# The recurrent step's chain on VectorE: gate transpose in two parts, two waits moved, sigmoid of f by itself

## The chip, the core and the metric

The kernel runs on one core of a Trainium2 chip. The metric is the device time of one execution in microseconds (us). The engines are TensorE (PE for its matmuls, PEld for its weight loads), VectorE (DVE), ScalarE (ACT), GpSimd (POOL) and SyncE (SP). Each runs its own instruction stream in order, and they wait for each other on semaphores.

## The reference

Four layers with residuals over x of shape (2, 2048, 512). The first two work on all tokens at once. The last two are LSTMs over the 2048 time steps, with 512 hidden units and a batch of 2:

```python
def step(carry, xp_t):
    prev_h, prev_c = carry
    h_bar = xp_t + prev_h @ Wh
    i, f, o = sigmoid of three quarters of h_bar
    g = tanh of the last quarter
    next_c = f * prev_c + i * g
    next_h = o * jnp.tanh(next_c)
...
x = x + _L0_cond_ref(...)
x = x + _L1_cond_ref(...)
x = x + _L2_cond_ref(x, cond_1024, ...)    # LSTM, 2048 steps
x = x + _L3_cond_ref(x, cond_1024, ...)    # LSTM, 2048 steps, on the output of L2
```

## The kernel before

The two LSTM layers, called L2 and L3 in the code, run side by side. L3 follows L2 by `LAG` = 25 steps, so that the first 25 steps of L2 and the last 25 of L3 have no partner. A chunk is 16 steps (`CH`); chunks 0 to 3 are written out, then a loop of 40 chunks runs three times, and the last ones are written out again. All engines take the steps in the same order: L2's step, L3's step, L2's next.

One step of one layer ("layer step"; there are 4096) is this. `matmuls` (L80) does 48 matmuls of 128x512 in bf16 (weights and state are split into three bf16 parts), in groups of four that stand in different columns of the array and run together. They leave the gates of the step in the PSUM bank `gates[l]`, and the last one raises the semaphore `mm`. Behind them PE does a small piece of the next chunks' input projection (`project`, L874, 8 matmul instructions), while both layers run.

The rest of the step, from `mm` until the new state is written, is called the chain here. It runs on DVE and ACT:

- DVE transposes the bank into `gates_t` (L1053, 512 columns: 16 blocks of 32, four each for i, f, g and o). ACT has copied the input's projection `xp` beside it earlier (L941, semaphore `xp`).
- DVE sums the three parts and `xp` for i, f, g (L1058, semaphore `pre`) and for o (L1059, `pre_o`).
- ACT: sigmoid of i and f in one instruction (L945, `if`), tanh of g (L947, `g`), sigmoid of o (L949).
- DVE: f*c (L1062, `fc`), then a scan that makes the new c of it, i and g (L1067, `c`).
- ACT: tanh of c (L951, `tanh`).
- DVE: o*tanh(c) (L1076, `h`), and two subtractions that split the new state into three bf16 parts (L1080 and L1083; the last raises `r2`).
- PE's next weight load of that layer (PEld L80) waits for `r2`; POOL adds the residual (L982, semaphore `res`) behind `r2`.

Between the scan and o*tanh(c), DVE has in every fourth layer step another transpose of 128x128 from PSUM (`turn_quarter`, L1022). Where a step has no partner, PE fills the time with matmuls nobody reads (`keep_warm`, L884).

An instruction carries one semaphore wait itself; where the code puts two in front of an instruction, the first is carried and the second becomes a wait instruction of its own ahead of it, which DVE's sequencer handles (DVEq in a trace).

Of the kernel before, what the change touches and what calls it, by code (L numbers as in the profile page):

```python
# [28 lines left out]
ALU = mybir.AluOpType  # L29
ACT = mybir.ActivationFunctionType  # L30
AXX = mybir.AxisListType.X

P = 128
NB = 2
# [4 lines left out]
C = 32  # L39
# [6 lines left out]
HB = NH * NB  # L46
# [11 lines left out]
NS = 1  # L58
NMS = NM // NS
# [622 lines left out]
def layers_and_recurrence(nc, ins, keep, turn, pool_stream, cut_done, x1_dram, out):  # L682
    cond_t = keep["cond_t"]
    PAIR = (L2, L3)
    with ExitStack() as ctx:
        m = Memory(nc, ctx)
# [14 lines left out]
        xp = [x.rearrange("p (i t n) -> p i t n", i=2, n=GB)  # L701
              for x in (m.sb("xp", [P, 2 * CH * GB])[:, :], keep["area"][1][:, 0:2 * CH * GB])]

        gates_t = [m.sb(f"gates_t{l}", [P, NMS, NS * NB + C]) for l in PAIR]
        pre = [m.sb(f"pre{l}", [P, GB]) for l in PAIR]

        gate_if = [m.sb(f"gate_if{l}", [P, 2, HB, 2]) for l in PAIR]
# [9 lines left out]
        gates = [sets[l][0] for l in PAIR]  # L717
# [3 lines left out]
        def banks(u, job):  # L721
            return sets[(3 * u + job) % 2]
# [6 lines left out]
        def blocks_of(s):  # L729


            units = (s,) if s < 12 else (2 * s - 12, 2 * s - 11) if s < 14 else ()
            return [(NFRONT + n // (2 * NH), n // NH % 2, n % NH) for n in units]

        names = ("mm", "xp", "trans", "pre", "pre_o", "if", "g", "fc", "c", "tanh", "h", "r1", "r2", "res",
                 "proj", "turn", "ready")
        S = [{n: m.sem(f"r{l}_{n}") for n in names} for l in PAIR]
        s_wx2 = m.sem("r_wx2")
# [42 lines left out]
        with nc.Block() as block:  # L781
# [151 lines left out]
            @block.scalar  # L933
            def _(act):
                def emit(t):
                    for s in range(t.steps):
                        for l in t.layers(s):
                            d, i = t.place(l, s)
                            if i == 0:
                                act.wait_ge(S[l]["ready"], t.quarters(d, 3))  # L940
                            act.copy(gates_t[l][:, :, 0:NS * NB], xp[l][:, t.slot(d), i, :].rearrange(  # L941
                                "p (m b) -> p m b", b=NS * NB)).then_inc(S[l]["xp"], 1)
                            n = t.count(l, s)
                            act.wait_ge(S[l]["pre"], n)
                            act.activation(gate_if[l][:, :, :, 1], pre[l][:, 0:2 * HB].rearrange("p (w n) -> p w n", w=2),  # L945
                                           ACT.Sigmoid).then_inc(S[l]["if"], 1)
                            act.activation(g_fc[l][:, :, 0], pre[l][:, 2 * HB:3 * HB], ACT.Tanh).then_inc(S[l]["g"], 1)  # L947
                            act.wait_ge(S[l]["pre_o"], n)
                            act.activation(gate_o[l][:, :], pre[l][:, 3 * HB:], ACT.Sigmoid)  # L949
                            act.wait_ge(S[l]["c"], n)  # L950
                            act.activation(tanh_c[l][:, :], g_c[l][:, :, 1], ACT.Tanh).then_inc(S[l]["tanh"], 1)  # L951
                        if t.number == 0:
                            for u, which, h in blocks_of(s):
                                if which:
                                    tiles.tanh(act, u, h, sets[1][h])
                                elif u + 1 < NTILE:

                                    act.wait_ge(tiles.s_store, u * DMA)
                                    turn.copy_block(act, u + 1, h, spare)

                for u in range(NFRONT):

                    if u:
                        act.wait_ge(tiles.s_store, u * DMA)
                    turn.copy(act, u + 1, banks(u, 1))
                    for h in range(NH):
                        tiles.tanh(act, u, h, banks(u, 2)[h])
                    act.wait_ge(tiles.s_x1, NH * u + NH)
                    src = tiles.x0_of(u).rearrange("p h (b t) -> p h b t", b=NB)
                    act.dma_start(x1_dram[:, :, :, TILE * u:TILE * u + TILE], src).then_inc(tiles.s_store, DMA)  # L970
                chunks(act, emit)
                store(act, -2, Chunk(0, NCH + 1), range(1, NJ, 2))

# [41 lines left out]
            def _(dve):  # L1015
# [16 lines left out]
                def between(l, t, s):  # L1032

                    for x in t.done_before(l, s):
                        turn_quarter(x[0], t, *x[1:])
                    if t.rows and s == ROWS_AT and l == t.layers(s)[-1]:
                        turn_rows(t, -2)

                def emit(t):
                    for step in range(t.steps):  # L1040
                        for l in t.layers(step):
                            s = S[l]
                            st = state[l]
                            n = t.count(l, step)

                            sums = pre[l][:, :].rearrange("p (m b) -> p m b", b=NS * NB)
                            terms = gates_t[l][:, :, 0:NS * NB + SPAN].rearrange(
                                "p m (k b) -> p m b k", b=NS * NB)[:, :, :, ::-1]
                            ifg = 3 * NH // NS

                            dve.wait_ge(s["xp"], n)
                            dve.wait_ge(s["mm"], n)
                            dve.transpose(gates_t[l][:, :, NS * NB:],  # L1053
                                          gates[l][:, 0:NMS * C].rearrange("p (m c) -> p m c", c=C)
                                          ).then_inc(s["trans"], 1)

                            dve.wait_ge(s["trans"], n)
                            dve.tensor_reduce(sums[:, 0:ifg], terms[:, 0:ifg], AXX, ALU.add).then_inc(s["pre"], 1)  # L1058
                            dve.tensor_reduce(sums[:, ifg:], terms[:, ifg:], AXX, ALU.add).then_inc(s["pre_o"], 1)  # L1059

                            dve.wait_ge(s["if"], n)
                            dve.tensor_tensor(g_fc[l][:, :, 1], gate_if[l][:, 1, :, 1], g_c[l][:, :, 1],  # L1062
                                              ALU.mult).then_inc(s["fc"], 1)

                            dve.wait_ge(s["fc"], n)
                            dve.wait_ge(s["g"], n)
                            dve.tensor_tensor_scan(g_c[l][:, :, :].rearrange("p n two -> p (n two)"),  # L1067
                                                   gate_if[l][:, 0, :, :].rearrange("p n two -> p (n two)"),
                                                   g_fc[l][:, :, :].rearrange("p n two -> p (n two)"),
                                                   0.0, ALU.mult, ALU.add).then_inc(s["c"], 1)  # L1070

                            between(l, t, step)

                            dve.wait_ge(s["res"], n)
                            dve.wait_ge(s["tanh"], n)
                            dve.tensor_tensor(part(st, 0), gate_o[l][:, :].rearrange("p (h b) -> p h b", h=NH),  # L1076
                                              tanh_c[l][:, :].rearrange("p (h b) -> p h b", h=NH),
                                              ALU.mult).then_inc(s["h"], 1)
                            dve.wait_ge(s["h"], n)
                            dve.tensor_tensor(part(st, 1), part(st, 0), upper(part(st, 0)),  # L1080
                                              ALU.subtract).then_inc(s["r1"], 1)
                            dve.wait_ge(s["r1"], n)
                            dve.tensor_tensor(part(st, 2), part(st, 1), upper(part(st, 1)),  # L1083
                                              ALU.subtract).then_inc(s["r2"], 1)
                        if t.number == 0:
                            for u, which, h in blocks_of(step):
                                if which:
                                    tiles.sum1(dve, u, h, sets[1][h], x1_aside[u])
                                else:
                                    tiles.sum0(dve, u, h, sets[1][h])  # L1090
                            if step == CH - 1:

                                dve.wait_ge(tiles.s_x1, NH * NTILE)
                                dve.memset(gates[L3][:, :], 0.0).then_inc(S[L3]["r2"], 1)
# [96 lines left out]
```

## Time and profile before

| what | value |
|---|---|
| time, median of 3 runs | 11978.62 us (11978.43 to 11982.7) |
| profiled execution: its own time, and its span | 11984.53 us, 11982.7 us |
| PE busy | 11879.4 us, 99% |
| DVE busy | 8271.9 us, 69% |
| ACT busy | 3084.4 us, 26% |
| mean granted TensorE clock | 0.999 |

A profile's span goes from the first to the last instruction. Matmuls overlap and their ends are modelled, so a busy PE may still hide short waits; the starts of the matmuls tell more. "Idle before" in a row is the time that the engine did nothing just before that instruction, and behind the arrow stands what ended it.

### The profile page before, as it was taken

Reading aid. Unit: us, or ns where it says so; the run is one execution under the profiler, and the core shown is the slowest. Engines: PE = TensorE matmul, PEld = TensorE weight load, DVE = VectorE, ACT = ScalarE, POOL = GpSimd, SP = SyncE. Lnnn points to the kernel's source line nnn. Section 1 sums busy time; section 2 is a strip of 40 time slices with the busy share of each in tenths; the row PEclk is TensorE's granted clock in tenths of the full one; section 3 lists DMA queues with packets and bytes.
Section 4 is the critical chain, followed back from the end, with each engine's and each line's share of the span. In section 5 each row is a group of like instructions: output and inputs, shape, how many; then the busy total and the mean of one; then the engine's idle time right before and its main releaser. Section 6 shows DMA issues by size and latency. Waiting matters only on the chain.

```text
span 11982.7 us, 420395 instructions
## 1 busy us (share of the span) xinstructions
PE 11879.4 (99%) x231988; PEld 2758.3 (23%) x100916; DVE 8271.9 (69%) x34054; ACT 3084.4 (26%) x20602; POOL 1421.3 (12%) x5238
## 2 busy tenths in 40 slices
PE   8999999999999999999999999999999999999998
PEld 5222222222222222222222222222222222222222
DVE  2577777777777777777777777777777777777765
ACT  2222222222222222222222222222222222222221
POOL 4011111111111111111111111111111111111110
PEclk9999999999999999999999999999999999999999
DMA  4000000000000000000000000000000000000000
GB/s 163 24 4 5 4 4 5 5 4 5 5 4 4 5 4 4 5 4 4 5 4 5 5 4 4 5 4 4 5 4 4 5 4 4 5 4 4 4 5 3
DMA packets 374421, 106.86 MB, mean 9 GB/s; under 512 B 349594, under 2 KB 357830, under 8 KB 372436
## 3 DMA queue, kind: packets, MB, share of 16 engines
q1 hardware_dynamic: 362372, 61.96, 2.8%
q8 instruction: 1313, 21.51, 0.7%
q0 software_dynamic: 3504, 11.56, 0.3%
q10 hardware_dynamic: 6560, 6.32, 0.2%
q14 instruction: 672, 5.51, 0.1%
HBM read 62.98 MB, written 16.78 MB: 7 GB/s over the span
## 4 chain that ended last, share of the span: by engine, by line
PE 95%; DVE 3%; issue 1%; ACT 1%; DVEq 0%; POOLq 0%; POOL 0%
PE bank L80 86%; PE bank L874 7%; DVE gates_t L1053 1%; PE bank L518 1%; PE bank L531 1%; DVE pre L1058 0%; ACT gate_if L945 0%; ACT tanh_c L951 0%; DVE g_c L1067 0%; DVE state L1076 0%; DVE state L1080 0%; DVE g_fc L1062 0%; DVE state L1083 0%; PE bank L484 0%; DVE turned L1022 0%
## 5 line engine op out<-in xcount | busy, mean ns | idle before, releaser
L80 PE MATMUL bank<-wh,state 128*6 128x512 bf16 x196608 | 11320.6, 379 | 55.5 <-DVE state L1083 44.9
L1053 DVE STREAM_TRANSPOSE gates_t<-bank 128x512 f32<-128x512 f32 x4096 | 2937.8, 717 | 976.0 <-PE bank L80 972.6
L80 PEld LDWEIGHTS bank<-wh,state 128*6 128x6 bf16 x65536 | 1558.6, 85 | 6431.8 <-issue 6262.9
L945 ACT ACTIVATE gate_if<-pre 128x16 f32<-128x16 f32 x4096 | 894.8, 218 | 7565.6 <-DVE pre L1058 7565.6
L1076 DVE TENSOR_TENSOR state<-gate_o,tanh_c 128x8 f32<-128x8 f32 x4096 | 690.2, 169 | 1124.2 <-ACT tanh_c L951 1028.6
L1062 DVE TENSOR_TENSOR g_fc<-gate_if,g_c 128x8 f32<-128x8 f32 x4096 | 689.1, 168 | 782.6 <-ACT gate_if L945 782.6
L951 ACT ACTIVATE tanh_c<-g_c 128x8 f32<-128x8 f32 x4096 | 854.9, 209 | 1101.6 <-DVE g_c L1067 1101.6
L1058 DVE TENSOR_REDUCE pre<-gates_t 128x24 f32<-128x96 f32 x4096 | 1036.8, 253 | 139.5
L982 POOL TENSOR_TENSOR x<-x1r,state 128x8 f32<-128x8 f32 x2048 | 436.5, 213 | 5461.8 <-DVE state L1083 5461.8
L982 POOL TENSOR_TENSOR y<-x,state 128x8 f32<-128x8 f32 x2048 | 436.1, 213 | 4948.5 <-DVE state L1083 4948.5
L1067 DVE TENSOR_TENSOR_SCAN g_c<-gate_if,g_fc 128x16 f32<-128x16 f32 x4096 | 784.2, 191 | 155.8 <-DVE g_fc L1062 17.9
L874 PE MATMUL bank<-wx,x 128*32 128x128 f32 x16384 | 799.7, 273 | 0.0
L874 PE MATMUL bank<-wx,x1p 128*32 128x128 f32 x16384 | 797.6, 273 | 1.5 <-DVE turned L1022 1.5
L874 PEld LDWEIGHTS bank<-wx,x 128*32 128x32 f32 x16384 | 491.3, 110 | 1316.2 <-issue 1121.5
L1080 DVE TENSOR_TENSOR state<-state 128x8 f32<-128x8 f32 x4096 | 692.3, 169 | 145.5 <-DVE state L1076 6.8
L874 PEld LDWEIGHTS bank<-wx,x1p 128*32 128x32 f32 x16384 | 490.7, 110 | 1309.5 <-issue 1114.3
L947 ACT ACTIVATE g_fc<-pre 128x8 f32<-128x8 f32 x4096 | 790.5, 193 | 0.0
L1083 DVE TENSOR_TENSOR state<-state 128x8 f32<-128x8 f32 x4096 | 690.9, 169 | 143.2 <-issue 2.6
L949 ACT ACTIVATE gate_o<-pre 128x8 f32<-128x8 f32 x4096 | 787.0, 192 | 0.0
L1059 DVE TENSOR_REDUCE pre<-gates_t 128x8 f32<-128x32 f32 x4096 | 722.2, 176 | 0.0
L941 ACT COPY gates_t<-xp 128x32 f32<-128x32 f32 x2048 | 418.2, 204 | 6.4 <-POOL xp L991 5.4
L941 ACT COPY gates_t<-area 128x32 f32<-128x32 f32 x2048 | 418.1, 204 | 1.4 <-POOL area L991 1.4
(120 smaller groups left out, 1690.4 us busy)
## 6 DMA issues: line engine op xcount, KB each, us to landing
w<-in_w SPq DMA_DIRECT2D x8, 2048.0 KB, 11.6
out<-y_rows SPq DMA_DIRECT2D x1020, 8.0 KB, 1.8
wx<-in_x SPq DMA_DIRECT2D x16, 512.0 KB, 5.1
x1p<-x_t_all SPq DMA_DIRECT2D x128, 64.0 KB, 2.6
x1r<-x_t_all SPq DMA_DIRECT2D x128, 64.0 KB, 2.6
x_t_all<-wx ACTq DMA_DIRECT2D x6, 1024.0 KB, 4.8
wx<-in_Wh POOLq DMA_DIRECT2D x8, 512.0 KB, 4.3
wx<-in_Wh POOLq DMA_DIRECT2D x16, 256.0 KB, 4.4
```

The source lines that it names most:

```text
L80: return pe.add_instruction(mybir.InstMatmult(name=nc.get_next_instruction_name(), engine=mybir.EngineType.PE, ins=[pe.lower_ap(moving), p ...
L874: mm = pe.matmul(proj[l][q % 2][C * j:C * j + C, 0:QN], tokens, w[:, j, QM * q:QM * q + QM, :], start=(h == 0), stop=(h == NH - 1), tile_p ...
L941: act.copy(gates_t[l][:, :, 0:NS * NB], xp[l][:, t.slot(d), i, :].rearrange("p (m b) -> p m b", b=NS * NB)).then_inc(S[l]["xp"], 1)
L945: act.activation(gate_if[l][:, :, :, 1], pre[l][:, 0:2 * HB].rearrange("p (w n) -> p w n", w=2), ACT.Sigmoid).then_inc(S[l]["if"], 1)
L947: act.activation(g_fc[l][:, :, 0], pre[l][:, 2 * HB:3 * HB], ACT.Tanh).then_inc(S[l]["g"], 1)
L949: act.activation(gate_o[l][:, :], pre[l][:, 3 * HB:], ACT.Sigmoid)
L951: act.activation(tanh_c[l][:, :], g_c[l][:, :, 1], ACT.Tanh).then_inc(S[l]["tanh"], 1)
L982: pool.tensor_tensor(dst[:, :, :, i:i + 1], src[:, :, :, i:i + 1], part(state[l], 0).rearrange("p h (b o) -> p h b o", o=1), ALU.add).then ...
L1053: dve.transpose(gates_t[l][:, :, NS * NB:], gates[l][:, 0:NMS * C].rearrange("p (m c) -> p m c", c=C)).then_inc(s["trans"], 1)
L1058: dve.tensor_reduce(sums[:, 0:ifg], terms[:, 0:ifg], AXX, ALU.add).then_inc(s["pre"], 1)
L1059: dve.tensor_reduce(sums[:, ifg:], terms[:, ifg:], AXX, ALU.add).then_inc(s["pre_o"], 1)
L1067: dve.tensor_tensor_scan(g_c[l][:, :, :].rearrange("p n two -> p (n two)"), gate_if[l][:, 0, :, :].rearrange("p n two -> p (n two)"), g_fc ...
```

## The change

The transpose takes i, f and g first (12 of 16 blocks), and o's four blocks in a second instruction behind the first sum; o's sum goes behind f*c. The wait for `xp` goes from the transpose to the sum, and in front of o*tanh(c) the waits for `tanh` and `res` change places. On ACT, f has a sigmoid of its own, ahead of i's.

```diff
@@ scalar @@
-act.activation(gate_if[l][:, :, :, 1], pre[l][:, 0:2 * HB].rearrange("p (w n) -> p w n", w=2),
-               ACT.Sigmoid).then_inc(S[l]["if"], 1)
+act.activation(gate_if[l][:, 1, :, 1], pre[l][:, HB:2 * HB], ACT.Sigmoid).then_inc(S[l]["f"], 1)
+act.activation(gate_if[l][:, 0, :, 1], pre[l][:, 0:HB], ACT.Sigmoid)
 act.activation(g_fc[l][:, :, 0], pre[l][:, 2 * HB:3 * HB], ACT.Tanh).then_inc(S[l]["g"], 1)
@@ vector @@
-dve.wait_ge(s["xp"], n)
-dve.wait_ge(s["mm"], n)
-dve.transpose(gates_t[l][:, :, NS * NB:],
-              gates[l][:, 0:NMS * C].rearrange("p (m c) -> p m c", c=C)
-              ).then_inc(s["trans"], 1)
+banked = gates[l][:, 0:NMS * C].rearrange("p (m c) -> p m c", c=C)
+dve.wait_ge(s["mm"], n)
+dve.transpose(gates_t[l][:, 0:ifg, NS * NB:], banked[:, 0:ifg]).then_inc(s["trans"], 1)
 
 dve.wait_ge(s["trans"], n)
+dve.wait_ge(s["xp"], n)
 dve.tensor_reduce(sums[:, 0:ifg], terms[:, 0:ifg], AXX, ALU.add).then_inc(s["pre"], 1)
-dve.tensor_reduce(sums[:, ifg:], terms[:, ifg:], AXX, ALU.add).then_inc(s["pre_o"], 1)
+dve.transpose(gates_t[l][:, ifg:, NS * NB:], banked[:, ifg:]).then_inc(s["trans_o"], 1)
 
-dve.wait_ge(s["if"], n)
+dve.wait_ge(s["f"], n)
 dve.tensor_tensor(g_fc[l][:, :, 1], gate_if[l][:, 1, :, 1], g_c[l][:, :, 1],
                   ALU.mult).then_inc(s["fc"], 1)
+dve.wait_ge(s["trans_o"], n)
+dve.tensor_reduce(sums[:, ifg:], terms[:, ifg:], AXX, ALU.add).then_inc(s["pre_o"], 1)
 ...
-dve.wait_ge(s["res"], n)
 dve.wait_ge(s["tanh"], n)
+dve.wait_ge(s["res"], n)
 dve.tensor_tensor(part(st, 0), ...).then_inc(s["h"], 1)
```

DVE's instructions of one layer step, before. Two names behind "waits" mean that the first is a wait instruction of its own ahead of this one, and the second is carried by it (r1 is layer L3).

```order
L1053 STREAM_TRANSPOSE gates_t<-bank 128x16x32 [waits r1_mm,r1_xp]
L1058 TENSOR_REDUCE pre<-gates_t 128x24 [waits r1_trans]
L1059 TENSOR_REDUCE pre<-gates_t 128x8
L1062 TENSOR_TENSOR g_fc<-gate_if,g_c 128x8 [waits r1_if]
L1067 SCALAR_TENSOR_TENSOR g_c<-gate_if,g_fc 128x16 [waits r1_g,r1_fc]
L1076 TENSOR_TENSOR state<-gate_o,tanh_c 128x4x2 [waits r1_tanh,r1_res]
L1080 TENSOR_TENSOR state<-state 128x4x2 [waits r1_h]
L1083 TENSOR_TENSOR state<-state 128x4x2 [waits r1_r1]
```

The same layer step now.

```order
L1053 STREAM_TRANSPOSE gates_t<-bank 128x12x32 [waits r1_mm]
L1057 TENSOR_REDUCE pre<-gates_t 128x24 [waits r1_xp,r1_trans]
L1058 STREAM_TRANSPOSE gates_t<-bank 128x4x32
L1061 TENSOR_TENSOR g_fc<-gate_if,g_c 128x8 [waits r1_f]
L1064 TENSOR_REDUCE pre<-gates_t 128x8 [waits r1_trans_o]
L1068 SCALAR_TENSOR_TENSOR g_c<-gate_if,g_fc 128x16 [waits r1_g,r1_fc]
L1077 TENSOR_TENSOR state<-gate_o,tanh_c 128x4x2 [waits r1_res,r1_tanh]
L1081 TENSOR_TENSOR state<-state 128x4x2 [waits r1_h]
L1084 TENSOR_TENSOR state<-state 128x4x2 [waits r1_r1]
```

The wait instructions ahead of the transpose and of o*tanh(c) were for `mm` and `tanh`; now the transpose carries `mm` and o*tanh(c) carries `tanh`, and the wait instructions stand for `xp` and `res`. A second transpose has come in front of f*c, and o's sum stands between f*c and the scan. With its wait instructions a layer step has 12 instructions on DVE, where it had 11.

ACT's instructions of one layer step of L3, before.

```order
L945 ACTIVATE gate_if<-pre 128x16 [waits r1_pre]
L947 ACTIVATE g_fc<-pre 128x8
L949 ACTIVATE gate_o<-pre 128x8 [waits r1_pre_o]
L951 ACTIVATE tanh_c<-g_c 128x8 [waits r1_c]
L941 COPY gates_t<-xp 128x16x2
```

The same stretch now.

```order
L945 ACTIVATE gate_if<-pre 128x8 [waits r1_pre]
L946 ACTIVATE gate_if<-pre 128x8
L947 ACTIVATE g_fc<-pre 128x8
L949 ACTIVATE gate_o<-pre 128x8 [waits r1_pre_o]
L951 ACTIVATE tanh_c<-g_c 128x8 [waits r1_c]
L941 COPY gates_t<-xp 128x16x2
```

The sigmoid over 16 columns has become two over 8, f's first, so the tanh of g is now the third in its row.

## Rows read from the trace of the kernel before

**Rows 1.** The page: the chain that ended last, by engine.

```profile
PE 95%; DVE 3%; issue 1%; ACT 1%; DVEq 0%; POOLq 0%; POOL 0%
```

**Rows 2.** Chain that ended last, 6000 to 6060 us: start, duration, what.

```profile
6000.81 2.59 PE bank L80 x48
...
6056.98 2.59 PE bank L80 x48
```

**Rows 3.** Chain that ended last, one whole loop, 11797.8 to 11803.4 us.

```profile
11797.86 2.78 PE bank L80 x48
...
11800.67 0.02 DVEq L1052
...
11800.74 0.73 DVE gates_t L1053
...
11801.49 0.26 DVE pre L1058
...
11801.78 0.23 ACT gate_if L945
...
11802.02 0.18 DVE g_fc L1062
...
11802.23 0.20 DVE g_c L1067
...
11802.45 0.22 ACT tanh_c L951
...
11802.70 0.02 DVEq L1075
...
11802.77 0.18 DVE state L1076
...
11803.39 2.75 PE bank L80 x45
```

**Rows 4.** Chain that ended last, steps without partner: the second and the last but one.

```profile
11839.29 2.78 PE bank L80 x48
...
11966.57 2.78 PE bank L80 x48
```

**Rows 5.** DVE's groups, 436 to 11736 us: count, busy us, mean ns, idle before.

```profile
L1053 DVE STREAM_TRANSPOSE gates_t<-bank 128x512 f32<-128x512 f32 x4009 | 2875.4, 717 | 836.7 <-PE bank L80 834.5
...
L1022 DVE STREAM_TRANSPOSE turned<-bank 128x128 f32<-128x128 f32 x1002 | 306.3, 306 | 5.8 <-issue 5.7
```

**Rows 6.** DVE in order of time: first and last of rows 5, and a late one.

```profile
436.38 0.72 DVE L1053 STREAM_TRANSPOSE gates_t<-bank 128x512 f32<-128x512 f32 x1 [2.93 <-PE bank L80]
...
11492.14 0.17 DVE L1083 TENSOR_TENSOR state<-state 128x8 f32<-128x8 f32 x1 [2.63 <-issue]
...
11736.13 0.72 DVE L1053 STREAM_TRANSPOSE gates_t<-bank 128x512 f32<-128x512 f32 x1 [0.20 <-PE bank L80]
```

**Rows 7.** Waits, 436 to 11736 us: total us, times, longest.

```profile
PEld bank L80 <- DVE state L1083: 56.0, 175, 2.6
...
DVE g_c L1067 <- DVE g_fc L1062: 17.5, 49, 0.4
```

**Rows 8.** Chain that ended last: ahead of a late L1076; two pieces of PE.

```profile
1176.22 0.40 issue
...
1030.71 2.76 PE bank L80 x48
...
4637.31 2.76 PE bank L80 x48
```

**Rows 9.** Instructions in order of time, 11801.6 to 11802.2 us: o's sum, ACT's row.

```profile
11801.66 0.17 DVE L1059 TENSOR_REDUCE pre<-gates_t 128x8 f32<-128x32 f32 x1
11801.78 0.22 ACT L945 ACTIVATE gate_if<-pre 128x16 f32<-128x16 f32 x1 [1.82 <-DVE pre L1058]
11801.90 0.19 ACT L947 ACTIVATE g_fc<-pre 128x8 f32<-128x8 f32 x1
11802.00 0.19 ACT L949 ACTIVATE gate_o<-pre 128x8 f32<-128x8 f32 x1
```

**Rows 10.** Windows: stretch, length, PE busy (x), PEld, DVE, ACT, POOL, clock, DMA, GB/s.

```profile
11795.20:11836.64 41.44, 40.99 (x720) 5.59 (x236) 29.35 (x123) 11.01 (x75) 3.54 (x17) 1.00 0.02 4
```

More of the change, by code:

```diff
@@ L733, in blocks_of @@
             return [(NFRONT + n // (2 * NH), n // NH % 2, n % NH) for n in units]
-        names = ("mm", "xp", "trans", "pre", "pre_o", "if", "g", "fc", "c", "tanh", "h", "r1", "r2", "res",
+        names = ("mm", "xp", "trans", "trans_o", "pre", "pre_o", "f", "g", "fc", "c", "tanh", "h", "r1", "r2", "res",
                  "proj", "turn", "ready")
@@ L1049, in emit @@
                             ifg = 3 * NH // NS
+                            banked = gates[l][:, 0:NMS * C].rearrange("p (m c) -> p m c", c=C)
+                            dve.wait_ge(s["mm"], n)
+                            dve.transpose(gates_t[l][:, 0:ifg, NS * NB:], banked[:, 0:ifg]).then_inc(s["trans"], 1)
+                            dve.wait_ge(s["trans"], n)
                             dve.wait_ge(s["xp"], n)
-                            dve.wait_ge(s["mm"], n)
-                            dve.transpose(gates_t[l][:, :, NS * NB:],
-                                          gates[l][:, 0:NMS * C].rearrange("p (m c) -> p m c", c=C)
-                                          ).then_inc(s["trans"], 1)
-                            dve.wait_ge(s["trans"], n)
                             dve.tensor_reduce(sums[:, 0:ifg], terms[:, 0:ifg], AXX, ALU.add).then_inc(s["pre"], 1)
-                            dve.tensor_reduce(sums[:, ifg:], terms[:, ifg:], AXX, ALU.add).then_inc(s["pre_o"], 1)
-                            dve.wait_ge(s["if"], n)
+                            dve.transpose(gates_t[l][:, ifg:, NS * NB:], banked[:, ifg:]).then_inc(s["trans_o"], 1)
+                            dve.wait_ge(s["f"], n)
                             dve.tensor_tensor(g_fc[l][:, :, 1], gate_if[l][:, 1, :, 1], g_c[l][:, :, 1],
                                               ALU.mult).then_inc(s["fc"], 1)
+                            dve.wait_ge(s["trans_o"], n)
+                            dve.tensor_reduce(sums[:, ifg:], terms[:, ifg:], AXX, ALU.add).then_inc(s["pre_o"], 1)
                             dve.wait_ge(s["fc"], n)
@@ L1072, in emit @@
                             between(l, t, step)
+                            dve.wait_ge(s["tanh"], n)
                             dve.wait_ge(s["res"], n)
-                            dve.wait_ge(s["tanh"], n)
                             dve.tensor_tensor(part(st, 0), gate_o[l][:, :].rearrange("p (h b) -> p h b", h=NH),
```

## The prediction, as it was made before the result

> **What bounds the kernel now.** I began with the chain that ended last: PE holds 95% of it [rows 1]. That does not settle it: the chain of a layer step runs beside the other layer's matmuls, so the question is how close it comes to setting the pace. I looked at three kinds of stretch.
>
> First, an undisturbed stretch with both layers. A layer's 48 matmuls begin every (6056.98 - 6000.81)/20 = 2.8085 us [rows 2], so the loop of one layer (its own step and the other's) takes 5.617 us. The pieces join without a gap: PE sets this pace.
>
> Second, a stretch near the end, where PE has no projection to do. There the loop is closed by the chain: from the start of a layer's matmuls to its next start are 11803.39 - 11797.86 = 5.53 us [rows 3], of which 2.78 are matmuls and 2.75 the chain. Steps without partner show the same, (11966.57 - 11839.29)/23 = 5.53 us [rows 4]. So a layer's own loop needs 5.53 us, and the pace with both layers leaves it only 5.617 - 5.53 = 0.09 us of slack. A chain that is late by more than that stops PE.
>
> Third, the whole stretch with both layers. From its first to its last transpose are 11736.13 - 436.38 = 11299.75 us [rows 6], with 4009 layer steps [rows 5]. At 2.8085 us they would take 11259.2 us, so 40.5 us are lost there. PEld waits 175 times for the new state, 56.0 us in sum [rows 7], in which some ordinary spacing is counted too. One of these waits is long: an L1083 that nothing shown held came 2.63 us late [rows 6], some 2.5 us for PE. The other 38 us are hiccups of DVE. 49 times the scan waits 17.5/49 = 0.36 us [rows 7] where 0.03 is usual (from f*c's end, 11802.02 + 0.18, to 11802.23 [rows 3]). Ahead of o*tanh(c) an example is 0.40 us, behind a wait instruction on DVE's sequencer that had just passed [rows 8], where 0.05 is usual [rows 3]. Minus the slack, such a hiccup costs PE 0.2 to 0.3 us. They belong to the place in the code: PE's piece behind one stands at 1030.71 and again at 4637.31 us [rows 8], 3606.6 us later, about one pass of the loop (1280 layer steps of 11299.75/4009 = 2.819). I read them as DVE's instructions arriving late.
>
> **The change part by part**, in the loop of rows 3, from the end of the matmuls at 11800.64 us.
>
> *Wait for mm.* Now the wait instruction passes at 11800.67 + 0.02, and the transpose starts at 11800.74, 0.10 after the matmuls; a wait that the instruction carries takes 0.01 to 0.03 (f*c after the sigmoid: 11801.78 + 0.23 to 11802.02) [rows 3]. Gain 0.07 us; bounds 0 and 0.08. The wait for xp that takes its place is met early: ACT copies xp while it waits for the next sum.
>
> *Wait for tanh.* The same: tanh ends at 11802.67, its wait instruction passes at 11802.72, o*tanh(c) starts at 11802.77 [rows 3]. Gain 0.07 us. The wait instruction is now for res, which POOL raised one loop earlier.
>
> *First transpose, 384 columns.* Not in the trace. It lies between 128 columns, 0.306 us, and 512, 0.717 us [rows 5]. On the line through both it takes 0.58 us: gain 0.14; bounds 0 and 0.41.
>
> *f alone.* ACT's 8-column instructions take 0.19, the 16-column one 0.22 [rows 9]: gain 0.03.
>
> *What is put in the way.* o's transpose, 0.31 us [rows 5], goes behind the first sum. Today o's sum starts 0.17 after that sum starts, before its 0.26 are over [rows 3, 9]. Taking the same for o's transpose, it runs from 0.17 to 0.48 after the start of the first sum, while f's sigmoid ends 0.29 + 0.19 after it and f*c could start at 0.50: hidden, barely. If nothing overlaps it ends at 0.57 and f*c is 0.07 later. Then o's sum, 0.17, stands between f*c and the scan. f*c could end 0.20 after its start, and today the scan follows; with o's sum in front, half overlapped, it comes at about 0.26. The tanh of g, third in ACT's row at 0.10 us spacing [rows 9], ends at about the same time and its wait instruction takes 0.07: also 0.26. So the scan loses 0.06 of what it gained. Bounds: 0, and 0.20 with no overlap.
>
> The scan is then at -0.07 - 0.14 - 0.03 + 0.06 = -0.18, and o*tanh(c) at **-0.25 us**; the loop falls from 5.53 to 5.28. The bounds are -0.11 (no overlap) and -0.31 (nothing lost). The L1022 transposes behind the scan still fit under the tanh of c. o's sigmoid, now wanted 0.03 after o's sum, is ready before the tanh of c.
>
> **The sum.** Steps without partner: 25 at the end, and 11 at the start (of the first 25, 14 have a piece of the first layers on PE beside them, by the code): 36 x 0.25 = 9.0 us. Both layers without projection: 720 matmuls are 15 layer steps in 41.44 us, 5.53 a pair [rows 10]; with two more such pairs before them some 9 pairs, 9 x 0.25 = 2.3 us. Both layers with projection: PE's 2.8085 stays, and this gives nothing by itself. But the slack grows from 0.09 to 0.34 us, and the hiccups (0.33 at the scan, 0.35 at o*tanh(c)) nearly vanish in it; those at the transpose and at o*tanh(c) also lose the wait instruction behind which they stood. Of 38 us I take 35. Sum 46 us: the profiled span of 11982.7 would be 11936.7. The median of the runs is 4.1 us under that span, so 11978.6 - 46 = **11933 us**.
>
> **A rule that speaks against it.** The rows show o's sum starting at 11801.66, before the first sum, 11801.49 + 0.26, is over [rows 3, 9]. The Trainium skill ("VectorE: DVE Perf Modes", The DRAIN you can't avoid) says that the next operation does not start until the pipe is empty, and adds that one that is not held starts earlier. By its first half the two new operations would come at full length, and the loop would be -0.11; by its second and by the rows, -0.25.
>
> A second rule: the place-bound hiccups cost 0.3 to 0.4 us by the rows [rows 7, 8]. The Trainium skill ("Runtime: NRT & Kernel Launch", Instruction fetch mechanics) says that crossing from one block of instructions to the next is mostly hidden. If these are such crossings, the trace disagrees; by the rule a twelfth instruction per layer step is free, and by the rows it brings a ninth more crossings, which the slack must cover.
>
> **The rivals.**
>
> *A. No overlap on DVE.* Loop -0.11: 36 x 0.11 + 9 x 0.11 = 5 us, and the slack 0.20 hides the smaller hiccups alone. If 125 of the 175 kept 0.15 each, 19 of the 38 us would go: 24 us in all, 11955. Against it stands the overlap in rows 3 and 9. Chance 12%.
>
> *B. The hiccups stay.* The code is longer and DVE rests less, so late instructions may strike other places, as hard as the new slack is wide. Then only 9.0 + 2.3 = 11 us come: 11967, no change that can be told. For it: they are bound to places, and the places move. Against: 0.34 us of slack is as much as the rows show. Chance 11%.
>
> *C. Slower: a transpose costs by the instruction, not by the column.* Place: L1053 and the new L1058. If each took 0.72, the first would gain nothing and o's would hold f*c from 0.50 to 0.91 after the first sum's start. The loop would be -0.07 - 0.03 + 0.03 + 0.41 + 0.06 - 0.07 = +0.33, 5.86 us against PE's 5.617: 0.24 x 2004 = 490 us for the pairs, some 12,470. It decides from 0.09 us of loop on, a sum of both transposes of about 1.2 to 1.3 us against the 0.89 that I take. Against it: 128 columns take 0.306 and 512 take 0.717 [rows 5]. With every smaller way in which the loop grows past its slack: chance 4%.
>
> *D. Nothing moves,* because PE holds 95% [rows 1]. Rows 3 and 4 speak against it; 3%.
>
> **How the numbers follow.** The forecast has 70%, and alone 11926 to 11944: the upper bound of the loop gives 36 x 0.31 + 9 x 0.31 + 36 = 50, 11929, and a shorter first transpose a little more. The range reaches to A and B, 11924 to 11968. What this measurement can tell from no change is 0.2%, 24 us: faster takes the forecast and half of A with some of B's upper end, 80%; same is B, D and the rest of A, 15%; slower 5%.
>
> **What would show it.** Steps without partner every 5.28 us; a first transpose of 0.58 and o's of 0.31 us; o*tanh(c) 0.03 after the tanh of c instead of 0.10; f*c not held by o's transpose; the undisturbed pace still 2.8085; PEld's waits for the new state in the long stretch down from 175 to a few tens. I am wrong if the loop shrinks by less than 0.15, or if waits of 0.3 us reach PE at new places.

## The result, and the profile after

The changed kernel takes 11932.97 us in the median of six runs (11929.58 to 11933.93), where the kernel before took 11978.88 us in the same comparison. The ratio is 0.996, with a 95% interval of 0.9947 to 0.9973: faster by 0.4%, 46 us. The forecast was 11933, with a range of 11924 to 11968.

The profiled spans are 53.4 us apart (11982.7 and 11929.3), more than the medians. Part of this lies ahead of the change: the first transpose of a recurrent step begins at 266.7 us after, as the next view shows, and the same view of the kernel before gave 273.7 us. The other runs below scatter between these two, so I compare from that point on.

The page of the kernel after: the chain that ended last by engine, then groups (line, engine, operation, out<-in, count | busy us, mean ns | idle before).

```profile
PE 98%; DVE 1%; ACT 0%; issue 0%; POOLq 0%; POOL 0%; DVEq 0%
...
L1053 DVE STREAM_TRANSPOSE gates_t<-bank 128x384 f32<-128x384 f32 x4096 | 2387.7, 583 | 1541.4 <-PE bank L80 1539.1
L945 ACT ACTIVATE gate_if<-pre 128x8 f32<-128x8 f32 x4096 | 862.8, 211 | 7277.2 <-DVE pre L1057 7277.2
...
L1058 DVE STREAM_TRANSPOSE gates_t<-bank 128x128 f32<-128x128 f32 x4096 | 1252.6, 306 | 0.0
```

PE's share of the chain rose from 95% [rows 1] to 98%. The first transpose takes 0.583 us and o's 0.306, as read off the line through [rows 5]. f's own sigmoid takes 0.211, not the 0.19 that I took.

The view of line L1053 of the kernel after (durations, first and last start):

```profile
L1053 DVE STREAM_TRANSPOSE gates_t<-bank x4096: 576/583/585, 266.7 to 11921.7; 128x384 f32<-128x384 f32 x196
```

One loop of a step without partner after, as the chain that ended last has it (start, duration, what). It answers to [rows 3, 4].

```profile
11802.07 2.78 PE bank L80 x48
11804.85 0.02 issue
11804.87 0.59 DVE gates_t L1053
...
11805.49 0.27 DVE pre L1057
...
11805.78 0.22 ACT gate_if L945
...
11806.02 0.17 DVE g_fc L1061
11806.19 0.11 DVE pre L1064
11806.29 0.02 issue
11806.32 0.21 ACT gate_o L949
11806.52 0.20 ACT tanh_c L951
...
11806.75 0.18 DVE state L1077
...
11807.38 0.81 PE bank L80 x9
```

The loop is 11807.38 - 11802.07 = 5.31 us, 0.22 under the 5.53 of before. The transpose starts 0.02 after the matmuls (before 0.10), and o*tanh(c) 0.03 after the tanh of c (before 0.10). This view leads through o's sum and o's sigmoid, because ACT shows no idle time ahead of the tanh of c. The step before it, in order of time, shows that the scan still sets when the tanh of c starts:

```profile
11800.97 0.19 DVE L1068 TENSOR_TENSOR_SCAN g_c<-gate_if,g_fc 128x16 f32<-128x16 f32 x1
11801.00 0.21 ACT L949 ACTIVATE gate_o<-pre 128x8 f32<-128x8 f32 x1
11801.20 0.21 ACT L951 ACTIVATE tanh_c<-g_c 128x8 f32<-128x8 f32 x1
```

The tanh of c starts 0.04 after the scan's end (before 0.03) and 0.20 after the start of o's sigmoid, where 0.10 to 0.12 is enough for the next instruction on ACT [rows 9].

The long stretch with both layers, first and last transpose as in [rows 6], in order of time:

```profile
426.74 0.58 DVE L1053 STREAM_TRANSPOSE gates_t<-bank 128x384 f32<-128x384 f32 x1 [2.86 <-PE bank L80]
...
11689.18 0.58 DVE L1053 STREAM_TRANSPOSE gates_t<-bank 128x384 f32<-128x384 f32 x1 [0.35 <-PE bank L80]
```

It takes 11262.44 us, 37.3 less than before. At the undisturbed pace of 2.8085 us, which is the same after (2.808), its 4009 layer steps take 11259.3; 3.2 us are lost, where 40.5 were. The waits of this stretch say why; they answer to [rows 7].

```profile
DVE state L1077 <- ACT tanh_c L951: 793.6, 2884, 0.3
...
DVE g_c L1068 <- issue: 15.7, 40, 1.5
...
PEld bank L80 <- DVE state L1084: 3.2, 10, 1.3
```

Two more lines of the kernel before, from the same stretch as [rows 7]:

```profile
DVE state L1076 <- ACT tanh_c L951: 1005.0, 2889, 0.7
...
DVE state L1080 <- DVE state L1076: 6.6, 29, 0.2
```

PEld waits for the new state 10 times instead of 175. Two things did this. A part of DVE's lateness has gone: o*tanh(c) waits 0.3 us at the longest instead of 0.7, and the first subtraction (L1080 before, L1081 now), late 29 times before, has no such line any more. The scan is still late 40 times, but PE no longer meets that.

### The profile page after: what moved, and what is told of

It is laid out like the page before. It is cut to its first block, busy times and chain, and to the rows that moved or that the text cites. A ratio compares the mean times of both kernels' runs of the same rounds, so it can differ in the third digit from the quotient of the medians.

```text
span 11929.3 us, 428587 instructions
## 1 busy us (share of the span) xinstructions
PE 11848.8 (99%) x231988; PEld 2725.8 (23%) x100916; DVE 8640.0 (72%) x38150; ACT 3869.1 (32%) x24698; POOL 1421.0 (12%) x5238
## 4 chain that ended last, share of the span: by engine, by line
PE 98%; DVE 1%; ACT 0%; issue 0%; POOLq 0%; POOL 0%; DVEq 0%
PE bank L80 89%; PE bank L874 7%; PE bank L518 1%; PE bank L531 1%; DVE gates_t L1053 0%; PE bank L484 0%; DVE pre L1057 0%; ACT gate_if L945 0%; ACT tanh_c L951 0%; ACT gate_o L949 0%; DVE state L1081 0%; DVE state L1077 0%; DVE state L1084 0%; DVE g_fc L1061 0%; DVE pre L1064 0%
## 5 line engine op out<-in xcount | busy, mean ns | idle before, releaser
L1053 DVE STREAM_TRANSPOSE gates_t<-bank 128x384 f32<-128x384 f32 x4096 | 2387.7, 583 | 1541.4 <-PE bank L80 1539.1
L945 ACT ACTIVATE gate_if<-pre 128x8 f32<-128x8 f32 x4096 | 862.8, 211 | 7277.2 <-DVE pre L1057 7277.2
L1058 DVE STREAM_TRANSPOSE gates_t<-bank 128x128 f32<-128x128 f32 x4096 | 1252.6, 306 | 0.0
L949 ACT ACTIVATE gate_o<-pre 128x8 f32<-128x8 f32 x4096 | 855.1, 209 | 542.4
L946 ACT ACTIVATE gate_if<-pre 128x8 f32<-128x8 f32 x4096 | 796.7, 195 | 0.0
L1081 DVE TENSOR_TENSOR state<-state 128x8 f32<-128x8 f32 x4096 | 690.2, 168 | 139.9
```

Source lines behind the costliest of these rows:

```text
L945: act.activation(gate_if[l][:, 1, :, 1], pre[l][:, HB:2 * HB], ACT.Sigmoid).then_inc(S[l]["f"], 1)
L946: act.activation(gate_if[l][:, 0, :, 1], pre[l][:, 0:HB], ACT.Sigmoid)
L1053: dve.transpose(gates_t[l][:, 0:ifg, NS * NB:], banked[:, 0:ifg]).then_inc(s["trans"], 1)
L1058: dve.transpose(gates_t[l][:, ifg:, NS * NB:], banked[:, ifg:]).then_inc(s["trans_o"], 1)
```

## The experiments

Eight kernels ran, in two groups of four, each group on one chip with the kernel before beside it. The three theories that the expectations name: **slack** (a shorter chain pays by itself only where the chain closes the loop; elsewhere it gives slack that covers DVE's late moments), **places** (the late moments went because the code's places moved), **loop only** (only steps without partner and pairs without projection gain).

**The two waits alone** (waits_only).

```diff
-dve.wait_ge(s["xp"], n)
 dve.wait_ge(s["mm"], n)
 dve.transpose(gates_t[l][:, :, NS * NB:], ...)
 dve.wait_ge(s["trans"], n)
+dve.wait_ge(s["xp"], n)
...
-dve.wait_ge(s["res"], n)
 dve.wait_ge(s["tanh"], n)
+dve.wait_ge(s["res"], n)
```

> Before, with the two waits moved and nothing else; DVE's instructions keep their number and order. Theory 'slack': the loop falls by 2 x 0.07 to 5.39 us, so steps without partner and pairs without projection give 45 x 0.14 = 6 us, and the slack grows from 0.09 to 0.23, which leaves only the late scans, 49 x 0.10 = 5 us of the 38: about 36 us in all, 11943. Rival 'places' (the hiccups went because the code's places moved): the places have not moved, the 38 us stay, 11973. Rival 'loop only': 11973 too.

Measured: 11940.92 us (11938.86 to 11946.69), ratio 0.9968 (0.9955 to 0.998). The chain that ended last, ahead of the transpose:

```profile
11873.65 0.02 issue
11873.67 0.73 DVE gates_t L1052
```

and the waits of the long stretch:

```profile
DVE g_c L1067 <- DVE g_fc L1062: 17.6, 49, 0.4
PEld bank L80 <- DVE state L1083: 12.1, 52, 2.2
```

The loop is 5.39 us. The same 49 scans are late by as much as before, and PEld's waits fall from 175 to 52. The two lines that moved bring 38 of the 46 us, with DVE's code as long as before: 'slack' holds, 'places' and 'loop only' are out. The moved waits do both things here, though: they widen the slack, and they take late moments off DVE (the longest wait of o*tanh(c) is 0.3 us here too, and the late L1080 are gone). How much each brings this run does not tell; extra_round below has the slack alone.

**All but the waits** (no_waits_moved): the changed kernel with the waits as they were.

```diff
+dve.wait_ge(s["xp"], n)
 dve.wait_ge(s["mm"], n)
 dve.transpose(gates_t[l][:, 0:ifg, NS * NB:], banked[:, 0:ifg])...
 dve.wait_ge(s["trans"], n)
-dve.wait_ge(s["xp"], n)
...
+dve.wait_ge(s["res"], n)
 dve.wait_ge(s["tanh"], n)
-dve.wait_ge(s["res"], n)
```

> After, with the two waits put back as before; the split transpose and f's own sigmoid stay. The loop should be 5.31 + 0.14 = 5.45 us, the slack 0.17. Theory 'slack': the hiccups behind the wait instructions of the transpose and of o*tanh(c) come back and each costs PE about 0.19, some 24 us of the 38 are left; with 45 x 0.08 = 4 us from the loops the time is about 11961 (11952 to 11966). Rival 'places': the code is as long as after, the 38 us stay away, 11939.

Measured: 11960.88 us (11957.46 to 11965.71), ratio 0.9984 (0.9974 to 0.9994), loop 5.45 us. As 'slack' had it. The waits of its long stretch:

```profile
PEld bank L80 <- DVE state L1084: 31.6, 102, 1.6
DVE g_c L1068 <- issue: 15.9, 40, 1.7
```

**The mm wait alone** (mm_wait_only): the first half of waits_only.

```diff
-dve.wait_ge(s["xp"], n)
 dve.wait_ge(s["mm"], n)
 dve.transpose(gates_t[l][:, :, NS * NB:], ...)
 dve.wait_ge(s["trans"], n)
+dve.wait_ge(s["xp"], n)
```

> Before, with the wait for mm carried by the transpose and the wait for xp at the sum, and nothing else. Theory 'slack': loop 5.46, slack 0.16; the hiccups behind the transpose's wait instruction go, those at the scan cost 0.17 (49 times, 8 us), those at o*tanh(c) 0.20 (30 times, 6 us), a few others 2: 16 of the 38 us stay; with 45 x 0.07 = 3 us from the loops 11955 (11950 to 11960). Rivals 'places' and 'loop only': 11976.

Measured: 11954.63 us (11952.4 to 11958.81), ratio 0.9978 (0.9969 to 0.9988), loop 5.46 us: as 'slack' had it.

**More work on PE, the chain untouched** (extra_round).

```diff
 for x in t.beside(l, s):
     project(x[0], t, *x[1:])
+if len(layers) == 2:
+    keep_warm(1)
```

> Before, with one more set of four matmuls that nobody reads behind each layer step while both layers run (0.2157 us by the matmuls' starts); DVE's and ACT's code is untouched. The pace with both layers goes from 2.8085 to 3.024 us and the slack of a loop from 0.09 to 0.52 us, so DVE's hiccups of 0.2 to 0.4 us should still be there on DVE and cost PE nothing. 4027 layer steps x 0.2157 = 869 us more, less the hiccups. Theory 'slack': 11979 + 869 - 36 = 12812. Rivals 'places' and 'loop only': the 38 us stay, 12848.

Measured: 12814.85 us (12810.59 to 12816.78), ratio 1.0697 (1.0679 to 1.0715), 3 us above what 'slack' gave and 33 below the rivals. PE's pace in an undisturbed stretch, in the chain that ended last:

```profile
6000.97 2.59 PE bank L80 x48
...
6058.43 2.59 PE bank L80 x48
```

That is 57.46/19 = 3.0242 us a layer step. The waits of the long stretch:

```profile
DVE g_c L1069 <- DVE g_fc L1064: 17.6, 49, 0.4
DVE state L1082 <- DVE state L1078: 6.6, 29, 0.2
...
PEld bank L80 <- DVE state L1085: 2.1, 1, 2.1
```

This is the cleanest of the tests: DVE and ACT run the code of before, the same 49 scans are late, and PEld waits once. The stretch takes 12126.08 us against 4009 x 3.0242 = 12124.0, 2 us lost. A chain with the old length and 0.52 us of slack loses as little as the changed one.

**The same code at other places** (shifted).

```diff
+for k in range(64):
+    dve.memset(pad[:, k:k + 1], 0.0)
 for l in PAIR:
     st = state[l]
```

> Before, with 64 tiny writes to a tile that nobody reads ahead of DVE's whole program, while DVE has nothing to do; nothing else changes but the places of DVE's instructions in its memory. If the hiccups are instructions arriving late, as many come at other instructions (the late scans are no longer those 49, and other groups are late), and the time is that of before within 8 us: 11972 to 11988. Rival: the hiccups come from the work itself (semaphores, transfers, memory): the same 49 scans and 29 L1080 are late and the time is 11980.

Measured: 11969.93 us (11967.35 to 11975.38), ratio 0.9992 (0.9983 to 1.0002), 2 us below the range that I gave. The waits of its long stretch:

```profile
DVE state L1081 <- DVE state L1077: 8.7, 38, 0.2
DVE g_c L1068 <- DVE g_fc L1063: 7.5, 21, 0.4
```

The first line was 29 times and is 38, the second was 49 and is 21. The late moments follow the places of DVE's instructions, not the work: they are instructions that arrive late. The trace of the kernel before says more, when DVE's instructions are counted in their order, the wait instructions with them: within one pass of the loop the late scans stand whole multiples of 128 instructions apart (16, 16 and 17 of them in the three passes), all 29 late L1080 lie on the same grid, and behind each of these 78 a packet of 8192 B goes out on an instruction queue within 0.6 to 1.2 us. In shifted, with the 64 writes counted, the grid is the same and other instructions lie on it.

This one shift changed the time by 9 us, a tenth of a per cent. Its short late moments cost some 12 us less than before, by the table below; but it has three pauses of over 2 us, where the kernel before has one.

**f's own sigmoid, undone and alone** (f_not_alone, f_only). The first is the changed kernel, the second the kernel before.

```diff
-act.activation(gate_if[l][:, 1, :, 1], pre[l][:, HB:2 * HB], ACT.Sigmoid).then_inc(S[l]["f"], 1)
-act.activation(gate_if[l][:, 0, :, 1], pre[l][:, 0:HB], ACT.Sigmoid)
+act.activation(gate_if[l][:, :, :, 1], pre[l][:, 0:2 * HB].rearrange("p (w n) -> p w n", w=2),
+               ACT.Sigmoid).then_inc(S[l]["f"], 1)
```

f_only makes the opposite edit to the kernel before.

> After, with one sigmoid for i and f as before. In the profile after, the scan starts when o's sum ends, and f*c is 0.007 us earlier at the most through f's own sigmoid (0.211 instead of 0.218). Theory 'slack': loop 5.31 to 5.32, 11933. Rival, the prediction's term for f (0.03 of loop): 45 x 0.03 = 1.4 us, 11934; no difference above 2 us in either. A time of 11940 or more would say that f's sigmoid matters to the slack.

> Before, with f's own sigmoid first and nothing else. With f's own sigmoid the tanh of g is the third in ACT's row, 0.10 us later, and the scan's wait instruction for g passes 0.07 before the scan. Theory 'g in the row': the scan comes 0.05 to 0.07 later, the loop is 5.59 us, the slack 0.02 to 0.04; 36 steps x 0.06 + 9 x 0.06 = 3 us, and some 170 hiccups cost 0.06 more each, 10 us: 11992 (11987 to 11997). Rival, the prediction's term for f: loop shorter by 0.01 to 0.03, 11974 to 11979.

Measured: without f's own sigmoid 11928.41 us (11924.84 to 11929.68), ratio 0.9956 (0.9939 to 0.9973); f's own sigmoid alone 11998.43 us (11996.41 to 12000.05), ratio 1.0016 (1.0006 to 1.0025). Both go against the prediction's term, and f_not_alone against both of its expectations: the part costs time. f_only is 1.4 us above the range of 'g in the row'. A step of f_only in order of time:

```profile
11943.14 0.20 ACT L947 ACTIVATE g_fc<-pre 128x8 f32<-128x8 f32 x1
11943.17 0.17 DVE L1062 TENSOR_TENSOR g_fc<-gate_if,g_c 128x8 f32<-128x8 f32 x1 [0.18 <-ACT gate_if L945]
...
11943.44 0.19 DVE L1067 TENSOR_TENSOR_SCAN g_c<-gate_if,g_fc 128x16 f32<-128x16 f32 x1
```

and of f_not_alone:

```profile
11867.92 0.19 ACT L947 ACTIVATE g_fc<-pre 128x8 f32<-128x8 f32 x1
...
11868.05 0.17 DVE L1061 TENSOR_TENSOR g_fc<-gate_if,g_c 128x8 f32<-128x8 f32 x1
11868.13 0.18 DVE L1064 TENSOR_REDUCE pre<-gates_t 128x8 f32<-128x32 f32 x1
11868.25 0.19 DVE L1068 TENSOR_TENSOR_SCAN g_c<-gate_if,g_fc 128x16 f32<-128x16 f32 x1
```

In f_only the tanh of g ends at 11943.34 and the scan starts 0.10 later, through the wait instruction for g that stands ahead of it: 0.27 after f*c's start, where it was 0.21 [rows 3]. In f_not_alone g ends at 11868.11, 0.14 before the scan, and the scan follows f*c's end by 0.03, with o's sum not yet over. The loops are 5.59 and 5.255 us. f_only leaves 0.03 us of slack, so every late moment costs PE 0.06 more than before.

**o's sum ahead of f*c** (o_sum_first), on f_not_alone.

```diff
+dve.wait_ge(s["trans_o"], n)
+dve.tensor_reduce(sums[:, ifg:], terms[:, ifg:], AXX, ALU.add).then_inc(s["pre_o"], 1)
 dve.wait_ge(s["f"], n)
 dve.tensor_tensor(g_fc[l][:, :, 1], ...).then_inc(s["fc"], 1)
-dve.wait_ge(s["trans_o"], n)
-dve.tensor_reduce(sums[:, ifg:], terms[:, ifg:], AXX, ALU.add).then_inc(s["pre_o"], 1)
```

> The version with one sigmoid for i and f, with o's sum ahead of f*c instead of between f*c and the scan. o's sum must wait for o's transpose, so f*c comes about 0.06 to 0.07 later: loop 5.255 + 0.06 = 5.32 us. Steps without partner and pairs without projection: 45 x 0.06 = 3 us; the slack falls from 0.36 to 0.30 and still hides nearly all: 11931 to 11934 beside 11928. Rival: the place of o's sum is free, since the tanh of g ends at about the same time: 11928.

Measured: 11930.55 us (11929.9 to 11938.8), ratio 0.9962 (0.9948 to 0.9976), loop 5.32 us as expected. The median is 2.1 us above that of f_not_alone, and the two intervals overlap; its profile kept the full clock at the last steps, where the first 48 matmuls of f_not_alone took 4.45 us instead of 2.76 at a granted clock of 0.50. The loop shows the place's worth, 0.07 us.

**All together.** The loss is the time from the long stretch's first transpose to its last, less 4009 times the undisturbed pace; the slack is two layer steps at that pace less the loop. The last column is the part of the loss in single long pauses: steps from one transpose to the next that exceed the pace by more than 0.7 us.

| kernel | loop, us | slack, us | lost in the long stretch, us | of it in long pauses, us |
|---|---|---|---|---|
| f_only | 5.59 | 0.03 | 53.5 | 4.0 |
| before | 5.53 | 0.09 | 40.5 | 4.0 |
| shifted | 5.53 | 0.09 | 31.3 | 6.5 |
| mm_wait_only | 5.46 | 0.16 | 20.2 | 3.8 |
| no_waits_moved | 5.45 | 0.17 | 22.8 | 2.2 |
| waits_only | 5.39 | 0.23 | 7.2 | 1.9 |
| after | 5.31 | 0.31 | 3.2 | 1.8 |
| o_sum_first | 5.32 | 0.29 | 1.1 | 1.9 |
| f_not_alone | 5.255 | 0.36 | 0.9 | 1.8 |
| extra_round | 5.53 | 0.52 | 2 | 1.9 |

What is left without the pauses is the price of the short late moments: 36.5 us before, 1.4 after, and nothing that can be told in the last three. In the kernel before, DVE's one long wait costs PE 2.3 us, and the matmuls behind it another 1.7:

```profile
11492.36 4.28 PE bank L80 x48
```

They take 4.28 us instead of 2.59, because the granted clock fell meanwhile (0.50 from 11494.6 to 11496.4 us). f_only and mm_wait_only have such a fall in the long stretch too, the others have none there.

## Why the prediction was right, step by step

- **What bounds, and the slack of 0.09 us.** Right: extra_round and f_only move the slack to either side with DVE's code unchanged, and the loss follows.
- **The hiccups.** Right. Of 38 us 35 were to go; by the table 35 of 36.5 went, the late scans into the slack and those behind the two moved waits off DVE itself, as the prediction had it. The long wait was mis-sized: it cost 4.0 us with the slow matmuls behind it, not 2.5, and the long pauses after cost 1.8. These 2.2 us make the rest of the 37.3, and the prediction has no term for them. That the hiccups are late instructions was a reading then; shifted and the grid of 128 show it.
- **The two waits, 0.07 each.** Right: waits_only's loop is 0.14 shorter.
- **The first transpose, 0.14.** Right: 0.717 to 0.583 us.
- **f alone, 0.03.** Wrong in sign. f's own sigmoid takes 0.211, hardly less than both together (0.218), and it makes g the third in ACT's row. Undone, it gives 0.055 us of loop.
- **What is put in the way, 0.06.** The size was right, its cause half: I named o's sum and g as equal. f_not_alone has o's transpose and sum in the same place, and its scan follows f*c as before; the cost is g's alone, and so f's sigmoid's. The sum for the loop was 0.25 and 0.22 came: waits 0.14, transpose 0.134, f and g together -0.055.
- **Steps without partner and pairs without projection, 11.3 us.** From the first to the last transpose before (273.7 to 11975.0 us) and after (266.7 to 11921.7 us) 46.3 us went, 37.3 of them in the long stretch, so 9.0 are left here, 2.7 at the start and 6.3 at the end. With 0.22 of loop instead of 0.25, 45 such loops give 9.9; a clock that fell (below) took 1.6 back at the end, and the other 0.7 stays open. So 2.3 us fewer came here than forecast and 2.3 more in the long stretch: that the median is the forecast to the microsecond is luck, the mechanism is not.
- **The rivals.** A (no overlap): o's transpose runs under f's sigmoid, and the scan starts before o's sum is over in f_not_alone; its 11955 is out by the time too. Of the Trainium skill's rule ("VectorE: DVE Perf Modes", The DRAIN you can't avoid) the first half, that the next operation waits until the pipe is empty, does not describe these rows: that scan starts 0.06 us before o's sum ends. The second half, that one which is not held starts earlier, agrees with them. B and D are out by the result. C fell with the 583 and 306 ns.
- **The rule on instruction blocks.** With 0.09 us of slack the late moments cost PE 36.5 us here and 25 in shifted, with 0.3 of it and the waits moved 1.4. That crossings are mostly hidden (the Trainium skill, "Runtime: NRT & Kernel Launch", Instruction fetch mechanics) agrees with the trace of this kernel only in the second case. The twelfth instruction is an eleventh more, not the ninth that I wrote.

The best version is f_not_alone, 11928.41 us: the changed kernel with i and f in one sigmoid as before. By the ratios to the kernel before, its interval and the changed kernel's overlap. Its shorter loop (45 x 0.055 = 2.5 us) and smaller loss (2.3 us) make 4.8 us, near the 4.6 between the medians.

## What to carry to other kernels

When one engine seems always busy and another's chain runs beside it, measure the chain's own loop in a stretch where the busy engine has less to do; the difference to the pace is the slack, and what a late moment exceeds the slack by is paid in full, however rare it is. The second of two waits in front of an instruction becomes an instruction of its own: let the instruction carry the one that comes last, for 0.07 us a time; the late moments behind that wait instruction went with it here. Splitting an instruction so that its first half comes sooner pays only if the half is really shorter and if what stood behind it is not the next thing waited for.

## What was not expected of the hardware

TensorE's granted clock fell at the start of the last steps without partner after the change, and did not there before it. In windows (stretch, length, PE busy (x), the other engines, granted clock, DMA, GB/s), after:

```profile
11781.00:11787.30 6.30, 6.29 (x116) 0.80 (x36) 4.57 (x22) 2.23 (x15) 0.45 (x3) 1.00 0.01 1
11789.84:11791.50 1.66, 1.66 (x16) 0.23 (x8) 0.00 (x0) 0.00 (x0) 0.21 (x1) 0.50 0.00 0
```

PE had been idle from 11787.3 to 11789.84 us; its next matmuls ran at 0.50, the lower level of 1.2 GHz, and the 48 of that step took 4.38 us instead of 2.78. Before the change PE stood idle for 2.77 us at the same point and kept the full clock, and so did o_sum_first. Yet the kernel before lost it behind a shorter idle time, among the first steps without partner, where the clock was 0.50 from 376.3 to 378.9 us:

```profile
376.24 4.42 PE L80 MATMUL bank<-wh,state 128*6 128x512 bf16 x48 [2.32 <-DVE state L1083]
```

And extra_round, whose chain is as long as before's, lost it at the last steps too (0.50 from 12664.2 to 12665.8 us). So the length of the idle time does not decide it alone. Why is open; it is worth 1.6 us.

ACT's first sigmoid after a wait takes 0.211 us over 8 columns and 0.218 over 16, while i's sigmoid, right behind f's, takes 0.195 over 8. Being first costs 0.016 us, eight columns more 0.007.
